# One transformer layer with an fp4 gated layer on eight cores: two loads moved to the sync queue, the silu table loaded at another place, another order on all engines

### Which function is being tuned?

```python
def fp4_quant_dequant(x):                    # blocks of 16 along the last dim
    scale = max(max(abs(xb)) / 6.0, 1e-12)
    return nearest_of([0, .5, 1, 1.5, 2, 3, 4, 6], abs(xb / scale)) * sign * scale

def attn(x):                                  # 16 heads of 8, linear attention
    Q, K = elu(x @ Wq + bq) + 1, elu(x @ Wk + bk) + 1
    V = x @ Wv + bv
    out = Q @ (K^T V) / (Q @ sum(K) + 1e-6)   # per head
    x = layer_norm(x + out @ Wo + bo, g1, beta1)
    y = relu(x @ W1 + b1) @ W2 + b2
    return layer_norm(x + y, g2, beta2)

def ffn(x):                                   # 128 -> 352 -> 128, all operands fp4
    h = silu(fp4_linear(x, w_gate)) * fp4_linear(x, w_up)
    return fp4_linear(h, w_down)

x = x + ln(attn(ln(x)))                       # x: (16, 512, 128) float32
x = x + ln(ffn(ln(x)))
```

### What was edited?

Four edits. The loads of the bias rows, of the second group of x (`x_in[1]`) and of the output projection's weights (`wo_turned`) go from ScalarE's queue to the sync queue, as its second, third and next to last load; `cols` goes ahead of `w_fp4`. The warmer `load_silu()` on ScalarE, an activation of one column, moves from before `silu_gate(5)` to behind `affine2(1)`, which comes after the last exponential, `exp_q(3)`. WARM_UP goes from 24 to 20 and the other stay_busy calls change. The order of the calls on GpSimd, ScalarE, TensorE and VectorE and the tables of banks are new; the steps are the same.

```diff
-WARM_UP = 24
+WARM_UP = 20
-V_BANK = (2, 1, 0, 4)
-K_BANK = (1, 2, 5, 2)
+V_BANK = (2, 2, 0, 6)
+K_BANK = (1, 0, 3, 1)
...
             load(x_in[0][:, 0, :], tile_of(x, 0), first_x_loaded[0])
+            load(bias_f[:, 0:D], bias_rows[:, :], bias_loaded)
+            load(x_in[1], group_of(x, 1), x_loaded[1])
             load(w_at[:, 0:3 * D], w_attn[:, 0:3 * D], w_attn_loaded)
             for g in range(2, GROUPS):
                 load(x_in[g], group_of(x, g), x_loaded[g])
+            load(col[:, :], cols[:, :], cols_loaded)
             load(w_rows[:, :], w_fp4[:, :], w_fp4_loaded)
-            load(col[:, :], cols[:, :], cols_loaded)
+            load(wo_turned, w_attn[:, 3 * D:4 * D], wo_loaded)
             load(w_ff[:, :], w_ffn[:, :], w_ffn_loaded)
...
             act.dma_start(out=x_in[0][:, 1, :], in_=tile_of(x, 1)).then_inc(first_x_loaded[1], 16)
-            act.dma_start(out=bias_f[:, 0:D], in_=bias_rows[:, :]).then_inc(bias_loaded, 16)
-            act.dma_start(out=x_in[1], in_=group_of(x, 1)).then_inc(x_loaded[1], 16)
-            act.dma_start(out=wo_turned, in_=w_attn[:, 3 * D:4 * D]).then_inc(wo_loaded, 16)
...
             abs_w(2)
             affine2(1)
-            square2(2)
-            copy_oT(3)
+            load_silu()
             square3(0)
             copy_s(0)
...
             silu_gate(4)
             abs_h(2)
-            load_silu()
-            silu_gate(5)
             square6(0)
...
             first_turn(1)
-            stay_busy(1, 3)
+            stay_busy(1, 4)
             keys(0)
             values(0)
-            start_r(0)
             queries(0)
+            set_row_col()
             turn_u(1)
             keys_values(0)
...
             statistics1(1)
             split_bias(6)
             aggregate1(1)
             statistics1(2)
-            aggregate1(2)
             normalise1(1)
             feature_k(0)
+            aggregate1(2)
+            statistics1(3)
+            feature_q(0)
+            aggregate1(3)
             normalise1(2)
-            statistics1(3)
-            w_max(0)
-            w_max(1)
-            w_block_scale(0)
-            aggregate1(3)
             feature_k(1)
-            w_block_scale(1)
-            w_invert(0)
-            w_invert(1)
-            feature_q(0)
-            mask_kv(0)
             normalise1(3)
             feature_q(1)
+            mask_kv(0)
+            w_max(0)
...
```

More of the change, by code:

```diff
@@ L34 @@
 EPS_FEATURE = (P * EPS_LN) ** 0.5
-WARM_UP = 24
-UT_BANK = (0, 5, 0, 4)
-V_BANK = (2, 1, 0, 4)
-K_BANK = (1, 2, 5, 2)
[L42 to L61, removed]
+WARM_UP = 20
+UT_BANK = (0, 5, 1, 6)
+V_BANK = (2, 2, 0, 6)
+K_BANK = (1, 0, 3, 1)
+Q_BANK = (3, 5, 5, 0)
+KV_BANK = (6, 2)
+ATT_BANK = (1, 2, 7, 0)
+OT_BANK = (1, 3, 7, 5)
+R_BANK = (7, 1, 2, 1)
+N2T_BANK = (6, 6, 7, 6)
+S_BANK = (4, 0, 1, 0)
+T_BANK = (5, 5, 0, 3)
+VAR_BANK = (6, 4, 7, 4)
+W_BANK = (0, 2, 4)
+VT_BANK = (3, 5, 2, 6)
+GATE_BANK = (1, 3, 6, 0, 6, 1, 1, 5)
+UP_BANK = (2, 1, 7, 5, 0, 3, 7, 6)
+HT_BANK = (3, 4, 1, 5, 0, 0, 7)
+LAST_HT_BANK = (6, 0, 7)
+D_BANK = (2, 4, 1, 5, 3, 2, 4, 1)
+HID_BANK = ((3, 6, 3, 5), (7, 3, 3, 4), (2, 6, 7, 3), (4, 5, 6, 7))
+ROW_COL_BANK = 4
+WO_BANK = 2
+W2_BANK = 5
 def bfloat16_parts(value):
@@ L428, in h_scale_up @@
                                    ALU.mult).then_inc(hq_ready, 1)
-            build_centring()
+            build_head_mask()
             first_root(0)
             first_root(1)
+            build_centring()
+            root1(1)
             centre_x(0)
+            root1(2)
+            root1(3)
+            centre_x(1)
+            centre_x(2)
             pads()
[L435 to L438, removed]
             scale_centring()
-            root1(3)
+            centre_x(3)
+            root(0, 2)
             w_scale_down(0)
             w_scale_down(1)
-            root(0, 2)
+            root(1, 2)
             w_scale_up_(0)
             w_scale_down(2)
[L446 to L449, removed]
             root(2, 2)
             root(0, 3)
+            w_scale_up_(1)
+            w_scale_up_(2)
+            root(0, 4)
             root(3, 2)
-            root(0, 4)
+            root(1, 3)
             root(0, 5)
-            root(1, 3)
-            centre_x(3)
             root(1, 4)
+            root(1, 5)
             root(2, 3)
-            root(1, 5)
             root(2, 4)
@@ L657, in _ @@
             copy_v(0)
+            exp_q(0)
             copy_uT(1)
-            copy_wo()
-            copy_uT(2)
             exp_k(1)
             copy_v(1)
-            exp_q(0)
+            copy_uT(2)
             exp_q(1)
-            exp_q(2)
-            abs_w(0)
+            exp_k(2)
+            copy_wo()
             copy_v(2)
             copy_uT(3)
-            abs_w(1)
-            exp_k(2)
+            exp_q(2)
             copy_oT(0)
             copy_v(3)
+            square2(0)
@@ L673, in _ @@
             exp_k(3)
-            square2(0)
             normalise2(0)
-            exp_q(3)
-            copy_oT(1)
-            affine2(0)
-            abs_w(2)
[L680 to L688, removed]
+            copy_oT(1)
+            abs_w(0)
+            affine2(0)
+            abs_w(1)
+            copy_w2()
@@ L689, in _ @@
+            square2(1)
+            relu(0, 0)
+            exp_q(3)
+            copy_row_col()
+            relu(0, 1)
+            normalise2(1)
+            relu(0, 2)
+            relu(0, 3)
+            copy_oT(2)
+            abs_w(2)
             affine2(1)
-            square2(2)
-            copy_oT(3)
+            load_silu()
             square3(0)
             copy_s(0)
+            copy_oT(3)
+            square2(2)
             relu(1, 1)
+            relu(1, 0)
             normalise2(2)
-            relu(1, 0)
@@ L697, in _ @@
             relu(1, 3)
+            relu(1, 2)
+            square4(0)
+            affine2(2)
             square2(3)
-            square4(0)
-            relu(1, 2)
-            affine2(2)
+            square3(1)
+            copy_s(1)
+            relu(2, 1)
+            square5(0)
             normalise2(3)
-            square5(0)
-            copy_s(1)
-            square3(1)
             relu(2, 0)
-            relu(2, 1)
+            square4(1)
             relu(2, 2)
-            affine2(3)
@@ L710, in _ @@
             relu(2, 3)
             abs_v(0)
+            affine2(3)
+            square5(1)
+            square3(2)
             copy_w(0)
-            square4(1)
-            square3(2)
             copy_s(2)
+            copy_w(1)
             copy_vT(0)
-            copy_w(1)
-            square5(1)
+            abs_v(1)
             silu_gate(0)
-            relu(3, 2)
             square4(2)
             relu(3, 1)
+            relu(3, 0)
             silu_gate(1)
-            relu(3, 0)
@@ L725, in _ @@
-            abs_v(1)
+            relu(3, 2)
+            relu(3, 3)
             square5(2)
-            relu(3, 3)
             abs_h(0)
@@ L735, in _ @@
             silu_gate(3)
+            add_mean(0)
             abs_h(1)
-            add_mean(0)
+            square5(3)
+            copy_vT(2)
             copy_hT(0)
-            copy_vT(2)
-            square5(3)
             copy_w(2)
@@ L749, in _ @@
             abs_h(3)
+            silu_gate(5)
+            add_mean(1)
             copy_vT(3)
             abs_h(4)
-            add_mean(1)
             silu_gate(6)
-            add_mean(2)
-            add_mean(3)
             square6(1)
             silu_gate(7)
+            add_mean(2)
             abs_h(5)
@@ L762, in _ @@
             copy_hT(4)
+            add_mean(3)
+            abs_h(7)
             square6(2)
-            abs_h(7)
             square6(3)
+            copy_hT(5)
             square6(4)
-            copy_hT(5)
             copy_hT(6)
+            last_copy(0)
             square6(5)
-            last_copy(0)
             last_copy(1)
@@ L1014, in _ @@
             first_turn(1)
-            stay_busy(1, 3)
+            stay_busy(1, 4)
             keys(0)
             values(0)
-            start_r(0)
             queries(0)
+            set_row_col()
             turn_u(1)
             keys_values(0)
-            centre_wo()
-            turn_u(2)
+            start_r(0)
             keys(1)
             values(1)
+            turn_u(2)
             queries(1)
+            keys_values(1)
+            keys(2)
+            values(2)
+            centre_wo()
+            attend(0)
             queries(2)
[L1028 to L1031, removed]
             turn_u(3)
+            pe.wait_ge(wo_ready, 1)
             attend(1)
-            keys(2)
-            pe.wait_ge(v_ready, 3)
             turn_o(0)
+            queries(3)
             values(3)
+            project(0)
+            turn_o(1)
             keys(3)
-            project(0)
-            start_r(1)
[L1041 to L1048, removed]
+            keys_values(2)
+            pe.wait_ge(qT_ready, 3)
+            centre_w2()
```

(133 more changed lines are left out.)

34 lines of the change are left out of this document (12 added, 22 removed).

### What does the profiler show before the change?

The page is one execution under the profiler, slowest core; times in us unless marked ns, Lnnn a source line. Parts: engine busy times, 40 slices in busy tenths (PEclk is TensorE's granted clock), DMA queues, the critical chain, the costliest instruction groups (busy, mean ns, idle before and its releaser), DMA issues.

```text
span 76.9 us, 1494 instructions; the slowest of 8 cores (76.0 to 76.9 us)
## 1 busy us (share of the span) xinstructions
PE 66.9 (87%) x426; PEld 54.7 (71%) x426; DVE 55.4 (72%) x197; ACT 53.2 (69%) x177; POOL 45.4 (59%) x95
## 2 busy tenths in 40 slices
PE   3992499989999999999999999589999779998920
PEld 2761499979999898988989777187567445596910
DVE  3492789899947820035396669999999999999850
ACT  0571056838569679988997996759994559967730
POOL 6695398920280795442495716339367095979950
PEclk9999999999999999999999999999999999999996
DMA  0839920000000000000000000000000000001142
GB/s 6 232 94 276 275 107 0 4 0 9 0 0 0 0 0 4 0 9 0 0 0 0 0 0 0 0 0 0 0 0 0 9 4 0 4 0 34 40 131 68
DMA packets 2624, 2.51 MB, mean 33 GB/s; under 512 B 428, under 2 KB 2360, under 8 KB 2616
## 3 DMA queue, kind: packets, MB, share of 16 engines
q1 hardware_dynamic: 2160, 2.15, 9.3%
q10 hardware_dynamic: 456, 0.27, 1.4%
HBM read 1.89 MB, written 0.52 MB: 31 GB/s over the span
## 4 chain that ended last, share of the span: by engine, by line
PE 43%; DVE 28%; DMA 8%; ACT 5%; POOL 5%; issue 5%; ACTq 1%; POOLq 1%; DVEq 0%
DMA x_in<-in_x 8%; PE bank L905 7%; PE bank L918 7%; PE bank L793 7%; PE bank L779 5%; DVE silu L1387 4%; DVE bank L1391 4%; PE bank L868 3%; DVE silu L1405 3%; PE bank L858 2%; DVE h_y L1410 2%; PE bank L850 2%; POOL hq L427 2%; PE bank L983 2%; PE bank L912 2%
## 5 line engine op out<-in xcount | busy, mean ns | idle before, releaser
L386 POOL TENSOR_TENSOR rstd<-var_eps,minus_half 128x2 f32<-128x2 f32 x16 | 11.5, 720 | 16.6 <-ACT junk L507 11.9
L422 POOL TENSOR_TENSOR h_y<-silu,h_inv 128x352 f32<-128x352 f32 x8 | 6.5, 812 | 4.8 <-DVE h_inv L1401 4.6
L918 PE MATMUL bank<-hidT,w_centred 128*128 128x256 f32 x32 | 8.3, 386 | 0.5 <-ACT hidT L568 0.5
L905 PE MATMUL bank<-x1T,w_ff 128*128 128x256 f32 x32 | 8.5, 382 | 0.0
L1008 PE MATMUL bank<-ones 128*128 128x256 bf16 x44 | 7.3, 315 | 1.3 <-DVE ones L1428 1.2
L568 ACT ACTIVATE hidT<-bank,col 128x256 f32<-128x256 f32 x16 | 7.1, 473 | 0.0
L918 PEld LDWEIGHTS bank<-hidT,w_centred 128*128 128x128 f32 x32 | 5.7, 190 | 1.9 <-ACT hidT L568 1.3
L983 PE MATMUL bank<-wdT,hT 128*128 128x129 f32 (+1 forms) x48 | 6.5, 280 | 0.5 <-ACT hT L503 0.5
L1008 PEld LDWEIGHTS bank<-ones 128*128 128x128 bf16 x44 | 4.8, 114 | 2.6 <-DVE ones L1428 1.2
L983 PEld LDWEIGHTS bank<-wdT,hT 128*128 128x128 f32 (+1 forms) x48 | 5.9, 190 | 1.1 <-ACT hT L503 0.8
L905 PEld LDWEIGHTS bank<-x1T,w_ff 128*128 128x128 f32 x32 | 5.8, 190 | 1.0
(11 more groups left out here) (161 smaller groups left out, 191.6 us busy)
## 6 DMA issues: line engine op xcount, KB each, us to landing
w_rows<-in_w_fp SPq DMA_DIRECT2D x1, 560.0 KB, 7.5
w_ff<-in_w_ffn SPq DMA_DIRECT2D x1, 512.0 KB, 7.9
out_y<-y_out SPq DMA_DIRECT2D x8, 64.0 KB, 1.6
x_in<-in_x SPq DMA_DIRECT2D x2, 128.0 KB, 5.0
w_at<-in_w_attn SPq DMA_DIRECT2D x1, 192.0 KB, 2.5
x_in<-in_x ACTq DMA_DIRECT2D x1, 128.0 KB, 6.0
x_in<-in_x ACTq DMA_DIRECT2D x1, 64.0 KB, 2.4
x_in<-in_x SPq DMA_DIRECT2D x1, 64.0 KB, 2.3
```

Source lines behind the costliest of these rows:

```text
L386: pool.tensor_tensor(of_group(rstd[n], g), of_group(var_eps[n], g), minus_half[:, :], ALU.pow).then_inc(rstd_ready[n], 1)
L422: pool.tensor_tensor(blocks(h_y[k]), blocks(h[k]), spread(h_inv[k], HB), ALU.mult).then_inc(h_y_ready, 1)
L905: nc.tensor.matmul(hid_psum[g][c], w_ff[:, c * P:(c + 1) * P], x1T[g], start=True, stop=True).then_inc(hid_done[c], 1)
L918: last = nc.tensor.matmul(s_psum[g], w2[:, c * D:(c + 1) * D], hidT[g][c][:, :, :], start=False, stop=c == HC - 1)
```

### What were the times without the change?

| | us |
|---|---|
| median of 2 runs | 77.84 (77.76 to 77.92) |
| profiled execution, its time | 78.65 |
| its span, slowest core | 76.9 (cores 76.0 to 76.9) |
| PE busy | 66.9 (87%) |
| DVE busy | 55.4 (72%) |
| ACT busy | 53.2 (69%) |
| POOL busy | 45.4 (59%) |
| HBM read, written | 1.89 MB, 0.52 MB |

### Did it help?

Change in run time: -3.7%.

The changed kernel takes 75.20 us (75.09 to 75.32, 11 runs) where the kernel before takes 78.20 us: a ratio of 0.9633, 95% interval 0.9610 to 0.9656, so 3.7% faster. Runs over 1.5% above the fastest of their kernel, or with four cores of one half of the chip slower than the others at a lower clock, stay out of every ratio (here 79.77 and 84.27 us of the kernel before), which is why this one is not the quotient of the two medians. The profiled execution took 75.29 us, its slowest core has a span of 73.6 us (cores 72.8 to 73.6); before they were 78.65 and 76.9 us.

What follows compares the result with a forecast made beforehand. Limits: warm-up until 8.8 us, TensorE to about 41, VectorE from about 45 to 69. 77.84 less 1.8 (start) and 1.0 (table load) gave 75.0, set at 74.8 us for work running ahead; 8 in 10 between 73.3 and 76.7.

Steps and rivals of the forecast that it cites:

- the new orders and banks are neutral: Whole kernel: new orders and banks taken as neutral, with 0.2 us for four fewer warm-up matmuls against new collisions as noise.
- a gain can only come from the start or from the first silu: Whole kernel: gain must come from the start or the handover near 43 us; the middle keeps its work.
- the first projection starts 1.8 us earlier: Start: with x group two issued third on the sync queue, the projection starts near 7.0 instead of 8.80 us.
- Both landings: Start: second x group estimated to land at 4.4 us, attention weights, now fourth, near 5.2, both before bias_middle.
- The 2.5 us that the forecast went by: Start: attention weights landed 2.5 us after their issue in the kernel before; the basis for both landing estimates.
- this gain reaches the end: Start to end: the 1.8 us from the earlier first projection is subtracted in full from the kernel's 77.84 us.
- the table load leaves the first silu's path and 1.0 us is kept: Handover near 43 us: the warmer moves ScalarE's 1.28 us silu table load to about 27 us; 1.0 us kept.
- the way to the other side: Load at 27 us stalls relus, and later weight quantisation starts VectorE's full tail no sooner: gains eaten, 77.9 us.
- no table load is added: ScalarE: the silu table has all functions used after it, one load before and none later, so none is added.
- The sum, 74.8 us: Whole kernel: 77.84 - 1.8 - 1.0 = 75.0 us, taken as 74.8 since roots and weight quantisation can run ahead.
- The two named terms: Start and handover: 1.8 us from the earlier first projection and 1.0 us from the moved silu table load.

### Why the prediction came near the time, and which step of it failed

The main cause of the measured gain is that the new orders move work of VectorE into time in which it stood idle, and that the moved loads and the early table load make room for these orders; no part brings it alone. The largest piece is the stretch between the first and the last gated product (VectorE's product of silu and up, one for each tile), 1.75 us shorter; the earlier first projection gives 1.1 to 1.6 us. Ratios to the kernel before, on the same chip:

| loads moved | table loaded early | new orders | ratio |
|---|---|---|---|
| yes | | | 1.0022 |
| | yes | | 1.0094 |
| yes | yes | | 1.0115 |
| | | yes | 1.0054 |
| | yes | yes | 0.9948 |
| yes | | yes | 0.9759 |
| yes | yes | yes | 0.9633 |

The two rows with new orders and old loads contain a loss of TensorE's clock in nine of ten executions each; by the slowest cores that kept their clock, the first would be level with the kernel before (76.5 and 76.7 us) and the second some 1.3 us better (75.3 and 76.6 us).

- **That the new orders and banks are neutral: wrong, and this is the step that failed.** The forecast took the new orders and banks as worth nothing, give or take 0.2 us, and gave no reason. With loads and table load moved but the orders old, the kernel was 1.1% slower than before. The orders then bring 4.8% (0.9633 / 1.0115). The largest single term lies between the first and the last gated product, where VectorE is never idle for more than 0.3 us in all: 21.27 us before, 19.52 after. The new order does 1.25 us more of VectorE's quantisation before the first gated product, where VectorE stood idle for half of the time (busy 6.72 of 13.94 us). Putting five of those steps back behind the first gated product gave 20.80 us, 1.28 more, with the stretch ahead unchanged; the other 0.47 us were not tried. The forecast had it that a gain can only come from the start or from the first silu, since the middle keeps its work: that held for TensorE and not for VectorE; the busy digits of VectorE before, 0 to 5 from 27 to 38 us, showed the room.
- **That the first projection starts 1.8 us earlier, since VectorE no longer waits for the second x group: right in the wait, somewhat short in size.** It was 1.58 us on the profiled slowest cores (8.80 to 7.22 us); the median over the cores moved by 1.1 us, from 8.0 to 6.95, since the slowest core before was 0.8 us behind its median. Both landings were put too early: the x group was there at 6.15 us, not at 4.4, and the attention weights landed 4.9 us after their issue, not the 3.1 that a landing at 5.2 us meant, and became the last wait (0.56 us). The 2.5 us that the forecast went by were those of the second load in the queue on one core; over the eight cores it took 2.5 to 4.3 us as the second and 4.0 to 5.0 as the fourth load.
- **That this gain reaches the end: only with the new orders.** With the loads alone the slowest core began 1.70 us earlier (7.10 us) and had 0.12 us of that left at the first attention mask; it gave 1.40 us back at the centring of the output projection's weights, whose load now comes behind the fp4 weights. With that load put ahead of them the kernel was still 0.4% slower than before: VectorE waited up to 1.49 us for the fp4 weights at a maximum that its old order has early. The new orders have both steps later: centring behind the second and third group's projections, the maximum behind the attention mask. In turn they set the row and column constants early, and so need the columns' load early: with the new orders and the early table load but the old loads the kernel is only 0.5% faster than before. Its slowest core is 2.8 us behind that of the changed kernel, and of these some 1.0 us is lost clock (an estimate from the spans of the cores that kept it).
- **That the table load leaves the first silu's path and 1.0 us is kept: right in size, for the new orders.** With the load put back the stretch to the first gated product was 15.13 us instead of 14.08, and the kernel 1.3% slower than the changed one. With the old orders the early load cost 0.9%: it stood ahead of the copy that the fourth output projection needs, TensorE idled 1.23 us, and only 0.76 us came back later. The forecast had named such a stall as the way to the other side, at the relus; it came at a copy. In the changed kernel the load stands at 26.85 us, TensorE works on contractions and on the third output projection meanwhile, and has no wait in that stretch. ScalarE's old order, with 1.28 us more in it, would have been the thing to follow against TensorE's order.
- **That no table load is added: right**, two in both kernels. The Trainium skill ("ScalarE activation tables: per-element evaluation and per-set limits", section "What a function is on this engine") puts two functions of different sets one load of 1283 ns apart and asks for none within a set; the trace agrees, 1.28 us each. The Trainium skill's page "ScalarE: Activation LUTs", section "What ACT_TABLE_LOAD costs", adds a drain and comes to about 2.66 us for a switch. Here the measurement differs: in the changed kernel the activation before ended at 26.83 us, the load ran from 26.85 to 28.13 us and the next activation began at 28.14, so the switch cost 1.28 us.
- **The sum, 74.8 us, against 75.2 measured.** The two named terms, 1.8 and 1.0 us, stand in the result only because the orders were changed with them. Of the start, the profiled core kept 1.3 of its 1.58 us by the attention mask. The 1.0 us of the table load does not show as a shorter stretch before the first gated product (13.94 and 14.08 us): with the table load late the new orders make that stretch 15.12 us, and the early load takes it back to 14.08. The 1.75 us between the gated products were not foreseen. So the time came near by luck: terms that the forecast did not have made up for what its own terms lost.

Of the new orders only five steps on VectorE, with the ScalarE step among them, were put back by themselves. The banks, the orders of TensorE and GpSimd, the 0.55 us won between the first attention mask and the first variance of norm 3, the warm-up of 20 instead of 24 matmuls and the other calls that keep TensorE busy were not tried apart.

### What carries over to other kernels?

An order fixed by hand on four in-order engines is tuned to when its inputs land: after moving a load or a table load, walk each engine's list from that point and ask for every wait whether its data still comes first, and expect the next wait to be right behind the one removed. Where an engine is full to the end, count its busy time in the idle stretch before it; work moved ahead into that idle time came off one for one here (1.28 us). A part that brings nothing alone can be worth 3% with the others, as the loads were here, about a third of it by keeping TensorE's clock, so an edit is judged together with the order it needs.

### What did the runs show of the hardware?

- The place in the queue counts in the landing: over the eight cores the attention weights took 2.5 to 4.3 us as the second load and 4.0 to 5.0 as the fourth, and over the eight cores of one execution with the new loads the first projection lay between 6.7 and 8.3 us.
- An engine's step that waits for a load holds up steps that need nothing of it: with the loads moved, the output projection's weights ahead of the fp4 weights, and the old orders, keys ready on ScalarE at 11.4 us were taken up by VectorE at 12.84, behind a maximum that waited for the fp4 weights. The Trainium skill ("TensorE: Matmul & The Clock Gate", section "Architectural detail: the array is 16× 32×32, not 1× 128×128") calls the queues of ScalarE and VectorE strictly first in, first out; by that rule these steps must wait, and the trace agrees with these 1.49 us of idle VectorE.
- TensorE's granted clock can fall in the thin stretch before the first projection. With the new orders and the old loads it fell on four of the eight cores of the profiled execution, to 0.50 from about 8 to 11.5 us on the one told of here, that is 1.2 instead of 2.4 GHz, after three microseconds in which TensorE was busy for 0.24, 0.29 and 0.63 us. Those cores reached the first norm-3 variance at 31.1 to 31.9 us and the others at 29.8 to 30.8. A thin stretch alone does not decide it: in the kernel before, one core was busy for 0.34, 0.00 and 0.20 us from 6 to 9 us and kept 1.00. With only the table load moved, one core of eight fell to 0.50 from about 8.5 to 11.9 us, and its way from the first projection to the attention mask took 7.58 instead of 6.02 us.
- How often it falls goes with the start. With the new orders and old loads some core had a mean clock below 0.98 in 18 of 20 executions, in the kernel before in 11 of 42, with only the table load moved in 5 of 10, and with the new loads and the old orders (either place of the output projection's weights) in none of 20. In the changed kernel it was none of 12, but 4 of 8 in two kernels that differ from it only from 26 us on; why it falls in some executions and not in others stays open.
